# One product for a tile's values and router logits, values kept in memory, three pairs of banks for heads and scores

**Trace summary.** How to read it: one execution, slowest core, us unless ns; L and a number is a source line. 1 busy time by engine, 2 the same in 40 slices (tenths; PEclk the granted TensorE clock), 3 DMA queues, 4 the chain that set the end, 5 groups by cost and what they waited for, 6 DMA issues and landing times.

```text
span 509.3 us, 9934 instructions
## 1 busy us (share of the span) xinstructions
PE 503.7 (99%) x3410; PEld 462.0 (91%) x3411; DVE 403.3 (79%) x847; ACT 279.7 (55%) x466; POOL 198.9 (39%) x178
## 2 busy tenths in 40 slices
PE   8999999999999999999999999999999999999997
PEld 7898988888889999999999889899989898989897
DVE  5989457899997677677776379897969797887997
ACT  4777784246655465545555447472826454553652
POOL 0001021111005777777760371444363437262740
PEclk9999999999999999999999999999999999999999
DMA  8937276111223556786575640642344312121312
GB/s 303 413 116 275 86 287 252 38 58 33 62 63 108 178 187 184 230 295 207 184 156 133 225 169 22 189 121 63 84 148 132 84 58 77 43 77 48 82 54 74
DMA packets 31184, 71.27 MB, mean 140 GB/s; under 512 B 5312, under 2 KB 9792, under 8 KB 30112
## 3 DMA queue, kind: packets, MB, share of 16 engines
q1 hardware_dynamic: 23840, 51.80, 28.8%
q0 software_dynamic: 6864, 18.75, 14.6%
q10 hardware_dynamic: 432, 0.09, 0.1%
HBM read 43.34 MB, written 27.28 MB: 139 GB/s over the span
## 4 chain that ended last, share of the span: by engine, by line
PE 86%; DVE 8%; issue 2%; DMA 2%; ACT 1%; DVEq 0%
PE ps L808 55%; PE ps L1018 9%; PE ps L948 7%; PE ps L814 5%; PE ps L1050 5%; DMA ytab<-blk_y 2%; PE ps L903 1%; PE ps L861 1%; PE ps L965 1%; DVE pT L1334 1%; DVE acc L1431 1%; PE ps L912 1%; DVE place_hot L1523 1%; DVE sil L1412 1%; DVE hT L1334 1%
## 5 line engine op out<-in xcount | busy, mean ns | idle before, releaser
L795 POOL DMA_INDIRECT rows_y<-ytab,slot x64 | 82.5, 1289 | 87.8 <-DVE acc L1690 67.7
L765 POOL DMA_INDIRECT blk_x<-rows,row x79 | 83.7, 1060 | 49.0 <-DVE row L1538 22.7
L808 PEld LDWEIGHTS ps<-vv,pT 128*128 128x128 f32 x768 | 94.6, 189 | 1.3 <-DVE pT L1334 0.3
L808 PE MATMUL ps<-vv,pT 128*128 128x258 f32 x768 | 95.5, 283 | 0.1
L808 PE MATMUL ps<-xT,shared_w 128*128 128x512 f32 x384 | 92.7, 394 | 0.4 <-DVE sil L1412 0.3
L808 PEld LDWEIGHTS ps<-xT,shared_w 128*128 128x128 f32 x384 | 70.7, 188 | 15.6 <-issue 0.9
L808 PE MATMUL ps<-qT,xbT_hi 128*128 128x512 f32 x256 | 79.1, 390 | 0.0
L1018 PE MATMUL ps<-expert_w,blk_xT 128*128 x474 | 66.1, 288 | 0.7 <-DVE blk_xT L1334 0.7
L1018 PEld LDWEIGHTS ps<-expert_w,blk_xT 128*128 128x128 f32 x474 | 59.0, 190 | 1.1 <-issue 1.1
L1322 ACT ACTIVATE probs_f<-probs_f 128x1024 f32<-128x1024 f32 x32 | 33.8, 1056 | 41.4 <-DVE probs_f L1675 41.3
L1128 ACT ACTIVATE scored_t<-ps 128x1024 f32<-128x1024 f32 (+1 forms) x33 | 32.3, 996 | 43.6 <-PE ps L808 39.5
(11 more groups left out here) (166 smaller groups left out, 859.6 us busy)
## 6 DMA issues: line engine op xcount, KB each, us to landing
ytab<-blk_y SPq DMA_DIRECT2D x40, 256.0 KB, 2.8
keys<-xT SPq DMA_DIRECT2D x8, 1024.0 KB, 6.2
stage_e<-in_experts SPq DMA_DIRECT2D x16, 384.0 KB, 3.1
rows<-xn SPq DMA_DIRECT2D x8, 512.0 KB, 3.3
xbT_hi<-keys SPq DMA_DIRECT2D x8, 512.0 KB, 6.1
xbT_lo<-keys SPq DMA_DIRECT2D x8, 512.0 KB, 7.3
out<-acc SPq DMA_DIRECT2D x32, 128.0 KB, 1.8
acc<-in_x SPq DMA_DIRECT2D x7, 512.0 KB, 9.0
```

The source lines that it names most:

```text
L765: e.indirect_dma_start(out=blk_x[:, q, n, :], out_offset=None, in_=rows, in_offset=bass.IndirectOffsetOnAxis(ap=row[:, 2 * b + n:2 * b + n ...
L795: e.indirect_dma_start(out=rows_y[:, r, k, :], out_offset=None, in_=ytab, in_offset=bass.IndirectOffsetOnAxis(ap=slot[:, k, i:i + 1], axis=0),
L808: ins = e.matmul(dst, stationary(p, k), moving(q, k), start=(n == 0), stop=(n == total - 1))
```

**Old kernel.**

- median of 3 runs: 510.8 us (510.41 to 511.69)
- the profiled execution: 511.1 us, span 509.3 us
- TensorE matmul (PE): 503.7 us, 99%
- VectorE (DVE): 403.3 us, 79%
- ScalarE (ACT): 279.7 us, 55%
- GpSimd (POOL): 198.9 us, 39%
- granted TensorE clock: 1.00 over the whole span

**Computes.**

```python
xn = layernorm(x)
q, k, v = xn @ Wq.T + bq, xn @ Wk.T + bk, xn @ Wv.T + bv
z = softmax(q @ k.T / 16) @ v                      # per sequence
gates = softmax(xn @ Wg.T)                         # 16 experts, top 2, scores made to sum to 1
y = sum of score * (silu(xn @ We_gate.T) * (xn @ We_up.T)) @ We_down.T   # hidden width 128
shared = silu(xn @ Ws_gate.T) * (xn @ Ws_up.T) @ Ws_down.T               # hidden width 512
out = x + z + y + sigmoid(xn @ Wsg.T) * shared
```

**Change tried.** The router's 18 columns are joined to the value weights' 256. One product per tile with the tokens as stationary operand gives 274 columns in the early part, and the transposes of the logits go. ScalarE copies each result out of PSUM into one of three slots, and GpSimd takes the logits from it and splits the values into high and low parts, which are stored to memory and loaded again per sequence for attention. The first two tiles of chunks 0 and 1 use the banks of the shared expert's down product, which are free then. The late value products and their splits go. Heads and scores take turns on three pairs of banks, and heads of group 0 and 1 are made earlier. The query heads are kept in one buffer per group instead of one per sequence. The stores of the keys stand at steps of their own. The last pair of scores is copied in halves in group 0 too, and group 0's later gathers are issued ahead of its spread.

```diff
-RLO = 32
+VRC = D + RC
+VR = 3
+RINGS = 3
...
+    def vals(c, *tiles):
+        return [("vals", c, n) for n in tiles]
...
-        0: ([("router_split",), ("root", 1), ("stats", 2)], [("weights_hi", 3), ("invert", 1)], []),
-        1: ([("norm", 1), ("weights_lo", 3)], [("logits", 0)], []),
+        0: ([("root", 1), ("stats", 2)], [("weights_hi", 3), ("invert", 1)], []),
+        1: ([("norm", 1), ("weights_lo", 3)], [("value_split",)], [("keys_store", 0)]),
         2: ([], [("tokens_in", 1)], [("weights_lo", 4), ("weights_hi", 4), ("stats", 3)]),
-        3: ([], [], [("stats", 4)]),
+        3: ([], vals(0, 0, 1, 2), [("stats", 4), ("keys_store", 1)]),
         4: ([("weights_lo", 5)],
-            [("logits", 1), ("logits_turn", 0), ("weights_hi", 5), ("root", 2, 3), ("invert", 2, 3)],
+            [*vals(0, 3), *vals(1, 0, 1), ("weights_hi", 5), ("root", 2, 3), ("invert", 2, 3)],
             []),
-        5: ([("logits_turn", 1), ("best_experts", 0)], [], []),
-        6: ([("expert_load", 0)], [], []),
+        5: ([], vals(1, 2, 3), []),
+        6: ([("expert_load", 0), ("best_experts", 0)], [], []),
         7: ([("norm", 2), ("stats", 5)], [("stats", 6), ("norm", 3), ("expert_split", 0)], []),
         8: ([("tokens_in", 2)], [], []),
-        9: ([], [("tokens_in", 3), ("stats", 7)], []),
-        10: ([], [("logits", 2)], []),
-        11: ([("expert_load", 1), ("root", 4, 5, 6, 7), ("logits", 3), ("invert", 4, 5, 6, 7)],
-            [("logits_turn", 2)],
+        9: ([], [("tokens_in", 3), ("stats", 7)], [("keys_store", 2)]),
+        10: ([], vals(2, 0, 1), [("keys_store", 3)]),
+        11: ([("expert_load", 1), ("root", 4, 5, 6, 7), ("invert", 4, 5, 6, 7)],
+            vals(2, 2, 3),
             []),
-        12: ([("norm", 4)], [], [("logits_turn", 3)]),
-        13: ([], [("tokens_in", 4)], [("norm", 5), ("expert_split", 1)]),
-        14: ([], [("logits", 4)], []),
-        15: ([("norm", 6)], [("tokens_in", 5)], [("expert_split", 2)]),
-        16: ([], [("tokens_in", 6), ("norm", 7)], []),
-        17: ([("logits", 5)], [("logits_turn", 4), ("best_experts", 1)], []),
-        18: ([("tokens_in", 7)], [("expert_split", 3)], []),
-        19: ([("logits_turn", 5), ("logits", 6)], [], [("best_experts", 2)]),
-        20: ([], [("logits_turn", 6), ("logits", 7)], [("expert_split", 4)]),
-        21: ([], [("logits_turn", 7)], [("best_experts", 3)]),
+        12: ([("norm", 4)], vals(3, 0, 1), []),
+        13: ([], [*vals(3, 2, 3), ("tokens_in", 4)], [("norm", 5), ("expert_split", 1)]),
+        14: ([], vals(4, 0, 1), [("keys_store", 4)]),
+        15: ([("norm", 6)], [*vals(4, 2, 3), ("tokens_in", 5)], [("expert_split", 2)]),
+        16: ([], [*vals(5, 0, 1), ("tokens_in", 6), ("norm", 7)], [("keys_store", 5)]),
+        17: ([], [*vals(5, 2, 3), ("best_experts", 1)], [("keys_store", 6)]),
+        18: (vals(6, 0, 1), [("tokens_in", 7), ("expert_split", 3)], []),
+        19: ([], vals(6, 2, 3), [("best_experts", 2), ("keys_store", 7)]),
+        20: ([], vals(7, 0, 1), [("expert_split", 4)]),
+        21: ([], vals(7, 2, 3), [("best_experts", 3)]),
...
-        if b == PAIRS:
-            steps.append(("heads", 0, 0))
+        if b in (PAIRS - 1, PAIRS):
+            steps.append(("heads", 0, b - PAIRS + 1))
         if 0 < b <= PAIRS:
             steps.append(("blk_hidden", b - 1))
+        if b == PAIRS:
+            steps.append(("heads_split", 0, 0))
         if b == PAIRS + 1:
-            steps.append(("values_first", 0, 0))
+            steps.append(("heads_second", 0, 1))
...
-    ahead = {1: split("heads", 1, 1), 2: split("heads", 2, 0), 3: split("heads", 2, 1), 4: split("heads", 3, 0),
-             5: split("heads", 3, 1), 6: split("values", 3, 1)}
-    behind = {2: split("values", 1, 1), 3: split("values", 2, 0), 4: split("values", 2, 1), 5: split("values", 3, 0)}
+    ahead = {g: split("heads", *divmod(g + 2, 2)) for g in range(1, GROUPS - 2)}
...
-    steps += [("keys_load", 1), ("shift_in", 0), ("shift_in", 1), ("heads_second", 0, 0), ("heads_split", 0, 0), ("ones",), *split("values", 0, 0)]
+    steps += [("shift_in", 0), ("keys_load", 1), ("vals_load", 0), ("shift_in", 1), ("vals_load", 1),
+              ("heads_split", 0, 1), ("ones",)]
...
-            steps += [*(weigh(old) if g else []), *scores(g, 2), ("scores_max", g, 2), *(rows(new + 1) if g == 0 else [])]
+            steps += [*(weigh(old) if g > 1 else []), *scores(g, 2), ("scores_max", g, 2), *(weigh(old) if g == 1 else []),
+                      *([("rows_in", new + 1)] if g == 0 else [])]
...
+        if g in (3, 5):
+            steps.append(("vals_load", g // 2 + 1))
         if g == 0:
-            steps += [*split("heads", 0, 1), ("heads", 1, 0), ("tops", g), ("heads_split", 1, 0),
-                      ("values", 0, 1), *spread(g), ("values", 1, 0), ("less", new),
-                      ("values_split", 0, 1), ("less", new + 1), *spread_second(g), ("probs", new), ("values_split", 1, 0),
-                      ("less", new + 2), ("probs_hi", new), ("probs", new + 1), ("probs_hi", new + 1), ("probs_lo", new),
-                      ("less", new + 3), ("probs_lo", new + 1), *rows(new + 2), *rows(new + 3)]
+            steps += [("tops", g), *later_gather(new), *later_gather(new + 1), ("heads", 1, 0), *spread(g), ("less", new),
+                      ("probs", new), ("less", new + 1), ("heads_split", 1, 0), *spread_second(g), ("probs_hi", new),
+                      ("probs", new + 1), ("probs_lo", new), ("less", new + 2), ("probs_hi", new + 1), ("less", new + 3),
+                      ("probs_lo", new + 1), *rows(new + 2), *rows(new + 3)]
         elif not last:
-            steps += [("tops", g), *ahead[g], *weigh(old + 1), *spread(g), ("less", new), ("probs", new), ("less", new + 1),
-                      *spread_second(g), *behind.get(g, []), ("probs_hi", new), ("probs", new + 1), *rows(new),
+            steps += [("tops", g), *ahead.get(g, []), *weigh(old + 1), *spread(g), ("less", new), ("probs", new), ("less", new + 1),
+                      *spread_second(g), ("probs_hi", new), ("probs", new + 1), *rows(new),
...
+def early_vals(c, n):
+
+    return c < 2 and n < 2
...
+            elif kind == "vals" and early_vals(*step[1:]):
+                banks = [(("down", step[2]), step)]
+            elif kind in ("vals", "counts", "rows_map"):
                 banks = [(("turn", turn % 2), step)]
                 turn += 1
             elif kind in ("blk_turn", "mix"):
@@ -329,8 +347,8 @@
                 banks = [(("turn", 0), step)]
             elif kind == "down":
                 banks = [(("down", step[2]), step)]
-            elif kind in ("heads", "values", "scores"):
-                banks = [(("ring", ring % 2), step)]
+            elif kind in ("heads", "scores"):
+                banks = [(("ring", ring % RINGS), step)]
                 ring += 1
...
-        router = at("router", place_of(11) + 1024, [P, KD, P], F32R)
-        logits_t = at("logits_t", place_of(12) + 2560, [P, BANK])
+        value_f = at("value_f", place_of(12) + 2560, [P, KD, VRC])
+        value_w = at("value_w", place_of(14), [P, 2, KD, VRC], F32R)
+        vals_f = at("vals_f", place_of(12) + 2560, [P, VR, VRC])
+        vals_out = at("vals_out", place_of(10), [P, VR, 2, D], F32R)
...
-        qT = at("qT", r_ew, [P, 2, KD, NT], F32R)
+        qT = [at(f"qT{n}", where, [P, 2, KD, CHUNK], F32R) for n, where in enumerate((r_xr, r_ew))]
         vv = at("vv", r_ew + 4 * PART, [P, 2, 2, BT, VC], F32R)
         r_pT = r_ew + 4 * PART + 4 * 2 * 2 * BT * VC
         pT = [*(at(f"pT{n}", r_pT + n * PART, [P, 2, NT], F32R) for n in range(CT - 1)),
-              at(f"pT{CT - 1}", r_xr, [P, 2, NT], F32R)]
+              at(f"pT{CT - 1}", r_ew + PART, [P, 2, NT], F32R)]
...
-        LAST_PAIR = (GROUPS - 1, CT - 1)
+        HALVED = ((0, CT - 1), (GROUPS - 1, CT - 1))
...
+                elif kind == "vals":
+                    t = CT * a[0] + a[1]
+                    e.wait_ge(vals_lo, t + 1)
+                    e.dma_start(vals[t // BT, :, :, t % BT, :], vals_out[:, t % VR, :, :].bitcast(F32)).then_inc(
+                        vals_stored[t % VR], 16)
...
+                elif kind == "vals_load":
+                    b, r = a[0], a[0] % 2
+                    if b == 0:
+                        e.wait_ge(blk_downed, USED)
+                        for n, s in enumerate(vals_stored):
+                            e.wait_ge(s, vals_stored_upto(n, TILES))
+                    elif b >= 2:
+                        e.wait_ge(weighed, BT * (b - 1))
+                    for part in (HI, LO):
+                        e.dma_start(vv[:, r, part, :, 0:D].bitcast(F32), vals[b, :, part, :, :]).then_inc(vals_loaded[r], 16)
...
+                elif kind == "vals":
+                    t, r = CT * a[0] + a[1], (CT * a[0] + a[1]) % VR
+                    e.wait_ge(vals_copied, t + 1)
+                    if t >= VR:
```

(152 more changed lines are left out.)

106 lines of the change are left out of this document (49 added, 57 removed).

**Forecast.** TensorE was taken to bound the kernel, busy 503.7 of 509.3 us. From 510.8 us, 9 us less work and 3.5 us of new waits gave about 505 us, range 499 to 511, with 0.80 for faster.

**Effect.** The kernel now needs 2.0% more time.

The change makes the kernel slower: a median of 519.85 us (519.24 to 522.29, 8 runs) against 510.35 us (509.82 to 511.69, 8 runs), a ratio of 1.0197 with a 95% interval of 1.0176 to 1.0218. The prediction was 505 us, a gain; the time went the other way. The profiled execution took 519.35 us with a span of 517.3 us, 8.0 us more than before.

A forecast was written before the change was run, and what follows sets the result against it.

The forecast's parts named there:

- 8 to 10 us less work on TensorE: Whole kernel: late value matmuls (23.7 us), old logits (7.7 us) and transposes (2 to 4 us) go; 25.3 us is added.
- The new product: Early part: 192 added matmuls of 274 columns take about 0.132 us each, 25.3 us in all.
- the cost of new waits: 1 to 3 us mostly between groups 0 and 1, plus 1 to 2 us early; 3.5 us in the sum.
- the missing filler on TensorE: Late part: value matmuls no longer fill TensorE while VectorE makes the first group's probabilities; 1 to 3 us of waits.
- the 9.8 us of value remainders: Late part: VectorE, busy 44.6 of 50 us, loses this work, while a group of about 29 us on TensorE loses 3 us.
- The way to the other side: Three slots stall ScalarE, then TensorE, about 0.4 us per 32 tiles; group 0's softmax uncovered; about 514 us; slower: 0.11.
- the uncovered softmax of the first group: Late part, within the way to the other side: group 0 has no value products to cover its softmax; no separate size.
- The end of the kernel: Last part of the kernel: claimed to be as before, with no term in the sum.

**Why the prediction was wrong.**

- **That TensorE sets the time, and that work leaves it, was right.** The forecast was 8 to 10 us less work on TensorE. With the stalls repaired (rows added after the softmax, a tiny early subtraction on GpSimd, the heads' split ahead of the softmax) the kernel took 508.37 us, and TensorE's busy time was 496.3 us against 503.7 us, 7.4 us less, at full clock. The new product was not underrated: it was put at 0.132 us for 274 columns, and its matmuls follow each other every 0.128 us. The busy time of its row divided by its count gives 0.141 us, but that counts the ends of its short pieces, which run beside other matmuls. The prediction took its paces as such quotients too; from the starts, 258 columns take 0.120 us (24 matmuls in 337.96 to 340.84 us), where it had 0.124. Why the busy time fell by 7.4 us and not by 8 or more was not settled.
- **The step that failed is the cost of new waits, put at 3.5 us in all.** TensorE's idle time grew by 12.5 us (5.6 to 18.1 us). Besides, its busy time in the changed kernel is 499.2 us and not 496.3 us, 2.9 us more for the same work, which ran in part at half clock: 48 down matmuls took 7.5 us instead of 6.0 us, and 3.5 us of scores ran at 0.50. The sum closes: -7.4 + 2.9 + 12.5 = +8.0 us, the growth of the span from 509.3 to 517.3 us.
- **The main cause is two stalls of TensorE with the fall of its clock behind each.** Taking both away (the rows added after the softmax, and the tiny early subtraction on GpSimd) brought the kernel from 519.85 to 509.91 us, where the kernel before stood at 510.37 us in the same runs.
- **The larger stall, 5.7 us: rows added in the middle of the first softmax.** VectorE adds two tiles' gathered rows between the maxima of the first group's scores. The same steps stood there before the change and cost it a wait of 1.2 us. After it the scores follow the last expert block directly, so the gathers, which need that block's stored output, start 4.2 us behind the first score instead of 1.25 us, and VectorE waits 3.6 and 1.5 us. The heads' split that frees the next banks stands behind the first subtractions of the softmax, and TensorE idles 6.5 us. With those rows, and the gathers that follow them, moved behind the softmax, the kernel took 514.16 us. Holding back the new loads of values took away only the second wait and 1.7 us (518.13 us). Before the change TensorE had value products to do in that time and did not wait; with only the rows moved, 1.1 us of this wait was left, and a later one of 1.5 us appeared. The prediction looked for 1 to 3 us here and named the missing filler on TensorE; it had not asked what VectorE itself waits for once the scores start sooner after the blocks. It also set the 9.8 us of value remainders that VectorE loses beside a stretch of 50 us; they are eight of 1.2 us each over 205 us, and two of them fell into that stretch.
- **The smaller stall, 4.4 us: GpSimd's first subtraction.** It started 7.55 us after its operand was ready. ScalarE stood 5.8 us behind it for a slot, and with it the weights of the first down product; TensorE idled 3.1 us and then ran 48 matmuls in 7.5 us instead of 6.0 us. One subtraction of a single column placed some 7 us into the kernel took the gap away from there, and the kernel took 515.48 us. In the kernel before, the first instruction of this kind had been next in GpSimd's order for 34.3 us and started 0.09 us after its operand was ready. If it had the gap too, it passed unseen while the instruction waited for ScalarE. The Trainium skill, "GPSIMD Engine Reference", section "Instruction dispatch", says that the first call to a freshly loaded kernel of GpSimd's cores pays a load of about 6 us that no instruction in the profile shows; the gaps here are 7.55 and 11.48 us. That they are that load was not shown; what the runs show is that the first subtraction had the gap in front of it and later ones did not, and that the gap moves with it.
- **The way to the other side that the prediction named was half right.** It had ScalarE waiting in order behind the three slots and TensorE behind ScalarE, which is what happened once. But it gave a steady loss of 0.4 us on each of 32 tiles, and there was one stop of 7.55 us; with the gap moved the slots held TensorE up nowhere. Its 514 us was also too low: it named the uncovered softmax of the first group without a price, and not the clock.
- **The clock was no term of the sum at all.** It was 1.00 over the whole span before, where TensorE's longest wait was 1.5 us. After TensorE had stood idle 3.1 us it was granted 0.50 and 0.66 in 40 to 44 us, the 1.2 GHz level for most of it, which made the down matmuls 1.5 us longer. After 6.5 us of idle time (the clock fell at about 330 us, 3 us into the wait) it stayed at 0.50 until almost 337 us, 3.5 us into the next work, an estimated 1.75 us more. So the clock added half of its own length to the first wait and about a quarter to the second. This is no fixed price: with only the late wait left (6.7 us, in the kernel with the early subtraction) the clock was 0.50 for the first 5.1 us of work behind it.
- **The end of the kernel was taken as unchanged and is 1.5 us slower in idle time** (4.45 against 2.95 us in the last stretch). TensorE waits 1.1 and 0.5 us there for the probabilities, also with both stalls gone; before, it did not. What in the change brings this was not tried.

**What to carry to other kernels.**

When work is moved off the engine that bounds a kernel, ask of each step behind the place it left what that step itself waits for, and how much sooner that step now comes; a transfer that just arrived in time will not any more. Steps that wait for a transfer should not stand in an engine's order ahead of the steps on which the bound engine depends. Where the first use of an operation on an engine is slow, let it do a tiny one while it is idle. And price a stop of TensorE with the clock that follows it.

**What was not expected of the hardware.**

- GpSimd's first float32 subtraction of a program started 7.55 us late when it was the one of the first value tile, with the DMA idle in most of that time (a share of 0.00 from 28 to 34 us), and 11.48 us late when it stood at 7.0 us, in a stretch where the DMA share was 1.05 and 1.02 (7 to 12.7 and 12.7 to 18.5 us). Before it a copy, and in the first case a cast too, ran without such a gap. Why the second is longer is not settled.
- The same kind of first subtraction started 0.09 us after its operand in the kernel before, where it had been next in line for 34.3 us.
- Stops of TensorE of like length at the same place did not all bring its clock down. Behind 3.06 us in the changed kernel and 2.44 us in the one with the heads' split moved, the clock fell to 0.50 within some 1.5 us of work. Behind 2.56 us (rows added later) and 2.42 us (values loaded later) it stayed at 1.00, and there it fell behind the next stop of 2.2 us, at 54 us.
